# Attention of a decoder block: a new order of score, turned-score and value products in each tile's step

## The chip, the cores and the metric

The kernel runs on one core of one Trainium2 chip. The metric is the device time of one execution in microseconds (us), as the median of several executions. A step is one pass of the attention over a tile of 128 tokens. Engines are called PE (matrix products), DVE (vector), ACT (activations), POOL (general purpose) and SP (which issues the transfers).

## The reference

A decoder block on `x` (16, 64, 256) with a context of the same shape, in three parts: a recurrent layer of projections with ternary weights, a convolution and scans; then a cross-attention; then a gated feed-forward layer in 8-bit floats. The change is in the second part. There each of the 16 batch entries of 64 tokens by 256 columns is taken as 64 channels by 256 positions, so that two batch entries make one tile of 128 rows. Cut to what matters:

```python
q, k, v = Wq @ h + bq, Wk @ c + bk, Wv @ c + bv     # (b, 64, 256) each
q, k = rope(q), rope(k)                             # 8 heads of 8 channels
s = einsum('bhdq,bhdk->bhqk', q, k) / sqrt(8)       # 256 x 256 per head
o = einsum('bhqk,bhdk->bhdq', softmax(s), v)
x = x + Wo @ o + bo
```

`h` is the normalised output of the first part, `c` the context.

## The kernel before, in words

The 1024 tokens are NT = 8 tiles. Step j of the attention (j = 0 to 7) finishes tile j and prepares the tiles after it. A tile has two batch entries (b) of eight heads; eight heads are two groups (hg) of four, so u = 2b + hg counts four groups per tile. A group's four heads lie in four strips of 32 partitions of the stacks `qst` and `kst`, and they form two pairs, heads 0 and 1 and heads 2 and 3.

For each group the products are made twice. `scores` (L1429, products at L1442) makes queries by keys, a head of 128 x 512 in PSUM bank 0 or 1, only to find each query's largest score: DVE's `maxima` (L1097, L1103) reduces each bank. These maxima are transposed on PE (`maxima`, L1475, L1482), copied by ACT (L677, L682) and sent by SP (L327) as one more row into `qst`. `turned` (L1446, products at L1456) then makes keys by queries with the maximum already taken off, a pair of heads in banks 2 and 3 or 4 and 5, and ACT's `exps` (L684, L688) writes their exponentials, 128 x 1024 in one instruction, to one of four buffers `pt`. `weigh` (L1460, L1469) multiplies the exponentials of a group's four heads by the values, in four strips of 32 columns of PE, over the two halves k of the key positions, into bank 6, with a column of ones for the sum. In the step of tile j, scores are those of tile j + 1 and turned scores those of tile j.

Bank 7 serves all else in turn. Each use is a PE product and a reader, and `take` (L1355) makes PE wait until the last reader is done: `values` (read by ACT, L674), `maxima` (ACT), `project_qk` (L1359, L1373: queries or keys of tile j + 3, read by DVE's `cossin`, L1002, L1007), `divide` (L1486, L1492: transposes the value products that ACT's `weighted`, L690, L694, copied from bank 6; DVE's `divide`, L1107, divides by the sums), `back` (L1496, L1500, read by ACT, L700) and `output` (L1503, L1506, read by DVE's `residual`, L1119, L1122).

Each engine runs its instructions in the order in which the code issues them, and waits on semaphores: `s_full` and `s_read` (a score bank is written, is read), `t_full` and `e_ok` (turned scores, exponentials), `pv_ok` (a group's value products). The order is written out by hand in one `step` per engine: SP L357, POOL L508, ACT L709, DVE L1146, PE L1521. A score product waits for the reduction two before it, a turned pair for the exponential two before it. Step 0 is written out, steps 1 to 4 are a loop with two steps in its body, steps 5 to 7 are written out with less in them (`last` = 3, 2, 1): no tile is left to project in 5 to 7 and none to score in 7. PE's order in a step before is:

```python
turned(i, c, u, 0)       # heads 0 and 1
scores(i, c + 1, u, 0)   # heads 0 and 1 of the next tile
turned(i, c, u, 1)       # heads 2 and 3
weigh(i, c, u - 1)       # or the last group of tile j - 1
scores(i, c + 1, u, 1)
```

for u = 0 to 3, with the uses of bank 7 between them. After step 7 come the last group's value products, the two divides of the last tile (`divide(NT - 1, 0)` and `divide(NT - 1, 1)`) and the feed-forward layer, a chain of PE, ACT and DVE. New tiles reach the stacks by POOL (`rotate`, `low`), ACT (`high`, L655) and then SP: `keys` (L307), `queries` (L318), each after a turned product of the tile whose place they take, and `context` (L333), the context tile that `project_qk` reads.

Of the kernel before, what the change touches and what calls it, by code (L numbers as in the profile page):

```python
# [18 lines left out]
P = 128  # L19
TOK, D = 1024, 256  # L20
# [42 lines left out]
def decoder(nc, x, ctx, w_in, w_dt, w_x, w_out, chan, norm_w, att_qk, att_w, att_b, rope, ident, w_gate, w_lin, out):  # L63
# [4 lines left out]
    with ExitStack() as es:  # L68
# [79 lines left out]
        pt = [xc[:, i // 2, 2 * (i % 2):2 * (i % 2) + 2] for i in range(4)]  # L148
# [387 lines left out]
        def _(act):  # L536
# [196 lines left out]

# [53 lines left out]
        def _(dve):  # L787
# [358 lines left out]
            def step(i, c, last=9):  # L1146
# [7 lines left out]

                if last > 3:
# [4 lines left out]
                if last == 1:  # L1160
                    variances(*FSPAN[0])
# [19 lines left out]
                more(3, 1)  # L1181

# [45 lines left out]
            divide(NT - 1, 0)  # L1228
# [15 lines left out]
        def _(pe):  # L1244
# [184 lines left out]
            def scores(i, c, u, pair):  # L1429

                j, slot, b, hg = 2 * i + c, c % 2, u // 2, u % 2
                if hg == 0 and pair == 0:
                    pe.wait_ge(k_in[slot][b], 16 * 3 * (i + c // 2 + 1))
                    pe.wait_ge(st_in[slot][b], 16 * 4 * (i + c // 2 + 1))
                for e in range(2):
                    n = 16 * j + 4 * u + 2 * pair + e
                    g = 2 * pair + e
                    head = slice(32 * g, 32 * g + 32)
                    if not (isinstance(n, int) and n < 2):
                        pe.wait_ge(s_read, n - 1)  # L1440
                    for q in range(2):
                        last = pe.matmul(ps[:, e, q * D:(q + 1) * D], qst[slot][head, b, hg, q * P:(q + 1) * P],  # L1442
                                         kst[slot][head, b, hg, :], start=True, stop=True)
                    last.then_inc(s_full, 1)

            def turned(i, c, u, q):  # L1446

                j, slot, b, hg = 2 * i + c, c % 2, u // 2, u % 2
                if hg == 0 and q == 0:
                    pe.wait_ge(m_in[slot][b], 16 * (i + c // 2 + 1))  # L1450
                if not (isinstance(j, int) and 8 * j + 2 * u + q < 2):
                    pe.wait_ge(e_ok, 8 * j + 2 * u + q - 1)
                for k in range(2):
                    for g in (2 * q, 2 * q + 1):
                        head = slice(32 * g, 32 * g + 32)
                        last = pe.matmul(ps[:, 2 + g, k * D:(k + 1) * D], kst[slot][head, b, hg, k * P:(k + 1) * P],  # L1456
                                         qst[slot][head, b, hg, :], start=True, stop=True)
                last.then_inc(t_full, 1)

            def weigh(i, c, u):  # L1460
                j, slot, b, hg = 2 * i + c, c % 2, u // 2, u % 2
                if u == 0:
                    pe.wait_ge(v_read, j + 1)
                if hg == 0 and not (isinstance(j, int) and 2 * j + b == 0):
                    pe.wait_ge(o_read, 2 * j + b)
                pe.wait_ge(e_ok, 8 * j + 2 * u + 2)
# [244 lines left out]
```

## Time and profile before

| | |
|---|---|
| median of 3 runs | 336.35 us (336.17 to 337.71) |
| the profiled execution | 337.21 us |
| its span, first to last instruction | 335.3 us |
| busy in the span: DVE | 273.9 us (82%) |
| PE | 231.3 us (69%) |
| ACT | 170.6 us (51%) |
| POOL | 123.8 us (37%) |
| mean granted TensorE clock | 0.876 of 2.4 GHz |

A busy PE is not PE at its peak, since products overlap. A timeline row gives a start, a length, the engine, the line, output and inputs (in the program's names, under which `xpp` stands for the stacks, `xc` for `pt`, `dtt` for the values), a count of neighbouring instructions that were merged and, in brackets, the idle time before it with what ended it. The length of a merged row reaches from the first start to the last end.

### The profile page before, as it was taken

The page shows a single profiled execution, that of the slowest core. Times are in us where ns is not written, and L with a number is a line of the kernel's source. Part 1 is how long each engine was busy: PE and PEld are TensorE (multiplying, and loading weights), DVE is VectorE, ACT ScalarE, POOL GpSimd, SP SyncE. Part 2 cuts the span into 40 slices and gives each one's busy share as a digit, 9 for nine tenths or more (in the row PEclk, how much of TensorE's full clock was granted, in tenths as well). Part 3 has the DMA queues.
Part 4 walks back from the last instruction along what each step waited for, and adds up shares of the span by engine and source line. Part 5 has one row for each costly group of instructions (what it writes and reads, how often), then busy time and mean ns, then how long its engine had stood idle before and what let it go on. Part 6 is the DMA issues. An engine that isn't in the chain of part 4 may idle for free. (4 is left out here: it accounts for less than half of the span.)

```text
span 335.3 us, 6046 instructions
## 1 busy us (share of the span) xinstructions
PE 231.3 (69%) x2026; PEld 125.9 (38%) x2026; DVE 273.9 (82%) x502; ACT 170.6 (51%) x256; POOL 123.8 (37%) x145
## 2 busy tenths in 40 slices
PE   0495079194775950208397989898979888887995
PEld 0444024041263420006223444343434434345994
DVE  4798999999988899998976688888787878836564
ACT  1494129636202475131003577575757687695553
POOL 6942926844630174466404232313131720010000
PEclk9999669878997895556955699999999999999999
DMA  7930000018004100000110111111111111000011
GB/s 225 401 103 1 0 2 0 2 66 309 0 0 130 47 0 0 16 0 20 42 51 0 43 27 56 43 42 40 40 40 40 32 40 38 2 3 0 32 34 63
DMA packets 14895, 17.05 MB, mean 51 GB/s; under 512 B 2568, under 2 KB 12824, under 8 KB 14872
## 3 DMA queue, kind: packets, MB, share of 16 engines
q1 hardware_dynamic: 14872, 16.75, 15.3%
q8 instruction: 13, 0.21, 0.3%
q14 instruction: 10, 0.08, 0.1%
HBM read 10.30 MB, written 1.05 MB: 34 GB/s over the span
## 5 line engine op out<-in xcount | busy, mean ns | idle before, releaser
L1103 DVE TENSOR_REDUCE mx<-ps 128x2 f16<-128x512 f32 x128 | 82.1, 687 | 16.2 <-PE ps L1442 15.5
L688 ACT ACTIVATE xc<-ps 128x1024 f32<-128x1024 f32 x64 | 63.7, 1026 | 27.0 <-PE ps L1456 26.9
L1442 PE MATMUL ps<-xpp 32*128 32x256 f16 x256 | 38.5, 295 | 10.4 <-DVE mx L1103 9.8
L1469 PE MATMUL ps<-xc,dtt 128*32 128x256 f32 x512 | 36.0, 392 | 0.1
L1373 PE MATMUL ps<-xmw,attqk 128*64 128x256 f32 x64 | 21.5, 468 | 17.4 <-DVE taps L1007 16.4
L1335 PE MATMUL ps<-xq,W 128*128 128x512 bf16 x96 | 24.9, 423 | 12.3 <-issue 8.9
L1327 PE MATMUL ps<-xpp,taps 128*128 128x512 f32 x48 | 24.2, 661 | 4.3 <-ACT xc L583 4.3
L473 POOL TENSOR_TENSOR taps<-taps 128x256 f32<-128x256 f32 x16 | 11.7, 733 | 40.8 <-DVE taps L1007 40.8
L1442 PEld LDWEIGHTS ps<-xpp 32*128 32x128 f16 x256 | 11.5, 95 | 38.5 <-DVE mx L1103 25.7
L1456 PE MATMUL ps<-xpp 32*128 32x256 f16 x256 | 23.9, 281 | 0.2 <-ACT xc L688 0.2
L418 POOL TENSOR_TENSOR bb<-da,cc 128x512 f32<-128x512 f32 x8 | 13.4, 1681 | 24.6 <-DVE da L968 24.6
L1373 PE MATMUL ps<-taps,attqk 128*64 128x256 f32 x64 | 21.5, 468 | 0.0
L1335 PEld LDWEIGHTS ps<-xq,W 128*128 128x128 bf16 x96 | 10.0, 107 | 26.3 <-issue 13.3
L485 POOL TENSOR_TENSOR xpp<-taps,xpp 128x256 f16<-128x256 f32 x16 | 10.7, 671 | 24.0 <-ACT xpp L663 24.0
L1469 PEld LDWEIGHTS ps<-xc,dtt 128*32 128x32 f32 x512 | 16.0, 110 | 9.0 <-issue 4.4
L1373 PEld LDWEIGHTS ps<-xmw,attqk 128*64 128x64 f32 x64 | 8.9, 161 | 25.7 <-DVE taps L1007 16.8
L1007 DVE TENSOR_TENSOR taps<-ps,ropet 128x512 f32<-128x512 f32 x16 | 11.0, 687 | 7.7 <-PE ps L1373 7.7
L1219 DVE TENSOR_TENSOR uu<-ps,uu 128x1024 fp8e4<-128x1024 f32 x8 | 9.8, 1225 | 9.0 <-ACT uu L760 6.6
L446 POOL TENSOR_TENSOR bb<-bb,amb 128x512 f32<-128x512 f32 x8 | 11.3, 1445 | 15.3 <-ACT bb L597 15.3
L682 ACT ACTIVATE xpp<-ps 4x512 f16<-4x512 f16 x16 | 9.3, 578 | 15.0 <-PE ps L1482 14.9
L532 POOL TENSOR_TENSOR frs<-fve,nhalf 128x1 f32<-128x1 f32 (+1 forms) x3 | 2.6, 874 | 38.5 <-DVE fve L1144 38.5
L1327 PEld LDWEIGHTS ps<-xpp,taps 128*128 128x128 f32 x48 | 9.9, 213 | 17.9 <-issue 17.9
(162 smaller groups left out, 543.5 us busy)
## 6 DMA issues: line engine op xcount, KB each, us to landing
xpp<-xpp SPq DMA_DIRECT2D x96, 32.0 KB, 1.9
W<-w_x SPq DMA_DIRECT2D x1, 2048.0 KB, 13.1
W<-w_gate SPq DMA_DIRECT2D x1, 2048.0 KB, 7.4
X<-x_in SPq DMA_DIRECT2D x2, 512.0 KB, 5.0
W<-w_dt SPq DMA_DIRECT2D x1, 1024.0 KB, 8.5
W<-w_lin SPq DMA_DIRECT2D x1, 1024.0 KB, 9.9
X<-ctx_in SPq DMA_DIRECT2D x1, 1024.0 KB, 6.6
taps<-X SPq DMA_DIRECT2D x8, 128.0 KB, 2.0
```

The lines of the kernel that those rows point to most:

```text
L418: pool.tensor_tensor(bb[:, ct], da[:, ct], cc[:, ct], ALU.mult).then_inc(y_ok, 1)
L446: pool.tensor_tensor(dst[:, ct], dst[:, ct], amb[:], ALU.mult).then_inc(done, 1)
L473: pool.tensor_tensor(rot[qk], tqk[qk][:, 0], tqk[qk][:, 1], ALU.add).then_inc(qk_add[qk], 1)
L688: act.activation(pt[2 * (u % 2) + q], ps[:, 2 + 2 * q:4 + 2 * q, :], ACT.Exp).then_inc(e_ok, 1)
L1007: dve.tensor_tensor(tqk[qk], ps[:, bank, :].rearrange("p (a t) -> p a t", a=2), ropet[:], ALU.mult).then_inc(qk_read[qk], 1)
L1103: dve.tensor_reduce(mx[b][:, hg, :, 2 * pair + e], ps[:, e, :].rearrange("p (q k) -> p q k", q=2), AX, ALU.max, negate=True).then_inc(s_re ...
L1327: last = pe.matmul(ps[:, CONV[h] + ct % 2, :], taps[:, ct, k], xpp[:, h, ct, :, k:k + T], start=k == 0, stop=k == 3)
L1335: last = pe.matmul(dst, w3(first, k, n, slice(c0 + ct * P, c0 + ct * P + P)), xq[:, h, k, :], start=k == 0, stop=k == CT - 1)
L1373: last = pe.matmul(ps[64 * k:64 * k + 64, bank, r * D:(r + 1) * D], attqk[:, k, qk, r], src, start=True, stop=True)
L1442: last = pe.matmul(ps[:, e, q * D:(q + 1) * D], qst[slot][head, b, hg, q * P:(q + 1) * P], kst[slot][head, b, hg, :], start=True, stop=True)
L1456: last = pe.matmul(ps[:, 2 + g, k * D:(k + 1) * D], kst[slot][head, b, hg, k * P:(k + 1) * P], qst[slot][head, b, hg, :], start=True, stop ...
L1469: last = pe.matmul(ps[32 * g:32 * g + 32, 6, hg * D:(hg + 1) * D], vst[slot][:, b, k, GRP * hg + g, :], pt[2 * (u % 2) + g // 2][:, g % 2, ...
```

## The change

In a step, PE's work comes in eight slots, two per group u. A slot begins with a turned pair, now heads 2 and 3 first, then heads 0 and 1. The scores of the next tile stand beside it, from the other pair: first two turned products, then the first product of one head, two turned products, the second product of that head, and after that the second head. The value products of the group before are cut in two, key half 0 in a group's first slot and key half 1 in its second. `pt` has eight buffers, so that an exponential waits for value products of the step before; the four new ones lie in `pp` and `hh`, which are free by then. A slot ends with one use of bank 7. In order of slots 0 to 7 these are `values`, `maxima` of (j, 1), `project_qk` of keys, `divide` of (j - 1, 1), `back`, `maxima` of (j + 1, 0), `output` and `project_qk` of queries; `divide` of (j, 0) closes the step, where before it stood early in the next one. ACT's and DVE's orders follow. SP's and POOL's code is as it was. The core of the diff:

```diff
-        pt = [xc[:, i // 2, 2 * (i % 2):2 * (i % 2) + 2] for i in range(4)]
+        spare = lambda a, i: a[:].rearrange("p c b t -> p (c b t)")[:, i * 2 * HN:(i + 1) * 2 * HN].rearrange(
+            "p (g t) -> p g t", g=2)
+        pt = [xc[:, i // 2, 2 * (i % 2):2 * (i % 2) + 2] for i in range(4)] + [spare(pp, 0), spare(pp, 1), spare(hh, 0),
+                                                                              spare(hh, 1)]
...
             def exps(j, u, q):
-                act.wait_ge(t_full, 8 * j + 2 * u + q + 1)
-                if not (isinstance(j, int) and 4 * j + u < 2):
-                    act.wait_ge(pv_ok, 4 * j + u - 1)
-                act.activation(pt[2 * (u % 2) + q], ps[:, 2 + 2 * q:4 + 2 * q, :], ACT.Exp).then_inc(e_ok, 1)
+                act.wait_ge(t_full, 8 * j + 2 * u + (1 - q) + 1)
+                if not (isinstance(j, int) and j < 1):
+                    act.wait_ge(pv_ok, 4 * j + u - 3)
+                act.activation(pt[2 * u + q], ps[:, 2 + 2 * q:4 + 2 * q, :], ACT.Exp).then_inc(e_ok, 1)
...
-                exps(j, 0, 0)
+                exps(j, 0, 1)
                 if last > 2:
                     high(0, i, c + 2)
+                values(i, c)
+                exps(j, 0, 0)
                 maxima(i, c, 1)
-                exps(j, 0, 1)
-                values(i, c)
+                exps(j, 1, 1)
                 if not first:
                     weighted(j - 1, 1)
                 exps(j, 1, 0)
-                exps(j, 1, 1)
+                exps(j, 2, 1)
+                if not first:
+                    back(j - 1)
                 exps(j, 2, 0)
-                exps(j, 2, 1)
                 if last > 1:
                     maxima(i, c + 1, 0)
+                exps(j, 3, 1)
                 weighted(j, 0)
-                if not first:
-                    back(j - 1)
-                exps(j, 3, 0)
-                exps(j, 3, 1)
                 if last > 3:
                     high(1, i, c + 3)
+                exps(j, 3, 0)
...
                 if last > 3:
                     stats(j + 3)
                     dve.wait_ge(n_st, j + 4)
-                if not first:
-                    divide(j - 1, 0)
...
                 more(1, 0)
+                if last > 3:
+                    cossin(1, j + 3)
+                more(1, 1)
                 if not first:
                     divide(j - 1, 1)
-                more(1, 1)
-                if last > 3:
-                    cossin(1, j + 3)
                 more(2, 0)
                 more(2, 1)
-                if last > 3:
-                    cossin(0, j + 3)
                 more(3, 0)
                 if not first:
                     residual(j - 1)
                 more(3, 1)
+                if last > 3:
+                    cossin(0, j + 3)
+                divide(j, 0)
...
-            divide(NT - 1, 0)
             divide(NT - 1, 1)
...
-            def turned(i, c, u, q):
+            def turned(i, c, u, q, beside):
...
+                first = score(i, c + 1, u, 2 * (1 - q)) if beside else iter(())
                 for k in range(2):
                     for g in (2 * q, 2 * q + 1):
                         head = slice(32 * g, 32 * g + 32)
                         last = pe.matmul(ps[:, 2 + g, k * D:(k + 1) * D], kst[slot][head, b, hg, k * P:(k + 1) * P],
                                          qst[slot][head, b, hg, :], start=True, stop=True)
+                    scored = next(first, None)
                 last.then_inc(t_full, 1)
-
-            def weigh(i, c, u):
+                if beside:
+                    scored.then_inc(s_full, 1)
+                    scores(i, c + 1, u, 1 - q, (1,))
+
+            def weigh(i, c, u, k):
...
                 for u in range(4):
-                    turned(i, c, u, 0)
-                    if u == 0 and not first:
-                        divide(j - 1, 0)
-                    if u == 3 and last > 3:
-                        project_qk(0, i, c + 3)
-                    if last > 1:
-                        scores(i, c + 1, u, 0)
-                    turned(i, c, u, 1)
+                    before = (i, c, u - 1) if u else (i, c - 1, 3)
+                    turned(i, c, u, 1, last > 1)
+                    if u or not first:
+                        weigh(*before, 0)
+                    if u == 0:
+                        values(i, c)
+                    if u == 1 and last > 3:
+                        project_qk(1, i, c + 3)
+                    if u == 2 and not first:
+                        back(j - 1)
+                    if u == 3 and not first:
+                        output(j - 1)
+                    turned(i, c, u, 0, last > 1)
+                    if u or not first:
+                        weigh(*before, 1)
...
-                    if u == 3 and not first:
-                        output(j - 1)
-                    if u:
-                        weigh(i, c, u - 1)
-                    elif not first:
-                        weigh(i, c - 1, 3)
-                    if last > 1:
-                        scores(i, c + 1, u, 1)
...
+                    if u == 3 and last > 3:
+                        project_qk(0, i, c + 3)
+                divide(j, 0)
...
-            weigh(2, 3, 3)
+            weigh(2, 3, 3, 0)
+            weigh(2, 3, 3, 1)
...
             turn_x3(0, 0)
-            divide(NT - 1, 0)
             divide(NT - 1, 1)
```

## Rows read from the trace of the kernel before

**Rows 1.** Windows: the engines' busy time (PE PEld DVE ACT POOL) in three stretches, then clock, DMA share, GB/s.
```profile
180.00:190.00 10.00, 8.84 (x66) 4.22 (x66) 6.46 (x14) 5.08 (x8) 2.64 (x4) 0.50 0.09 27
226.76:243.33 16.57, 14.37 (x172) 7.07 (x170) 13.56 (x27) 11.26 (x17) 4.73 (x7) 1.00 0.14 41
264.53:278.72 14.19, 12.22 (x152) 5.86 (x150) 11.47 (x21) 10.57 (x15) 5.84 (x3) 1.00 0.13 36
```
**Rows 2.** Timeline of DVE, 226 to 244 us: start, length, line, tiles, [idle before <-releaser].
```profile
226.76 0.69 DVE L1007 TENSOR_TENSOR taps<-ps,ropet 128x512 f32<-128x512 f32 x1 [1.08 <-PE ps L1373]
227.37 1.28 DVE L1103 TENSOR_REDUCE mx<-ps 128x2 f16<-128x512 f32 x2
228.56 0.47 DVE L1122 SCALAR_TENSOR_TENSOR R<-ps,bo,R 128x256 f32 x1
229.56 1.29 DVE L1103 TENSOR_REDUCE mx<-ps 128x2 f16<-128x512 f32 x2 [0.52 <-PE ps L1442]
...
233.64 1.29 DVE L1103 TENSOR_REDUCE mx<-ps 128x2 f16<-128x512 f32 x2 [0.24 <-PE ps L1442]
234.85 0.40 DVE L1000 TENSOR_SCALAR xmw<-R,nmv,nrs 128x256 f32 x1
...
237.41 1.29 DVE L1103 TENSOR_REDUCE mx<-ps 128x2 f16<-128x512 f32 x2 [0.47 <-PE ps L1442]
...
240.96 1.29 DVE L1103 TENSOR_REDUCE mx<-ps 128x2 f16<-128x512 f32 x2 [0.46 <-PE ps L1442]
243.33 0.69 DVE L1007 TENSOR_TENSOR taps<-ps,ropet 128x512 f32<-128x512 f32 x1 [1.08 <-PE ps L1373]
```
**Rows 3.** Timeline of PE, 225 to 233 us.
```profile
225.63 0.43 PE L1373 MATMUL ps<-xmw,attqk 128*64 128x256 f32 x1
...
226.64 0.28 PE L1442 MATMUL ps<-xpp 32*128 32x256 f16 x2
226.66 0.28 PE L1456 MATMUL ps<-xpp 32*128 32x256 f16 x2
...
227.50 0.70 PE L1506 MATMUL ps<-cc,attw 128*128 128x256 f32 x2 [0.46 <-DVE taps L1007]
228.13 1.07 PE L1469 MATMUL ps<-xc,dtt 128*32 128x256 f32 x16
229.14 0.39 PE L1442 MATMUL ps<-xpp 32*128 32x256 f16 x4
...
229.73 0.66 PE L1492 MATMUL ps<-identf,cc 128*128 128x128 f32 x4
230.32 0.39 PE L1442 MATMUL ps<-xpp 32*128 32x256 f16 x2
...
232.04 0.33 PE L1482 MATMUL ps<-identh,mx 128*4 128x128 f16 x3 [0.73 <-DVE cc L1114]
232.16 0.42 PE L1469 MATMUL ps<-xc,dtt 128*32 128x256 f32 x3
```
**Rows 4.** Timeline of ACT: an exponential and the wait that ends before it.
```profile
227.17 1.02 ACT L688 ACTIVATE xc<-ps 128x1024 f32<-128x1024 f32 x1 [0.63 <-PE ps L1456]
```
**Rows 5.** Timeline of SP's queue: the key copies and the next context copy.
```profile
227.16 1.76 SPq L316 DMA_DIRECT2D xpp<-xpp  x3
...
232.14 0.53 SPq L337 DMA_DIRECT2D taps<-X  x1
```
**Rows 6.** DMA issues of the page: the context copies, count, KB each, us to landing.
```profile
taps<-X SPq DMA_DIRECT2D x8, 128.0 KB, 2.0
```
**Rows 7.** Timeline of PE: first turned scores of steps 0, 1 and 7, and the last divide.
```profile
181.44 0.63 PE L1456 MATMUL ps<-xpp 32*128 32x256 f16 x8
...
197.07 0.39 PE L1456 MATMUL ps<-xpp 32*128 32x256 f16 x4
...
290.79 0.28 PE L1456 MATMUL ps<-xpp 32*128 32x256 f16 x2
...
305.17 0.65 PE L1492 MATMUL ps<-identf,cc 128*128 128x128 f32 x4 [0.68 <-DVE cc L1114]
```

More of the change, by code:

```diff
@@ L1153, in more @@
                         maxima(j + 1, u, pair)
+                if last == 1:
+                    variances(*FSPAN[0])
                 if last > 3:
@@ L1157, in step @@
                     dve.wait_ge(n_st, j + 4)
-                if not first:
-                    divide(j - 1, 0)
-                if last == 1:
-                    variances(*FSPAN[0])
                 more(0, 0)
@@ L1427, in values, with score, scores @@
                 last.then_inc(v_full, 1)
-            def scores(i, c, u, pair):
+            def score(i, c, u, g):
                 j, slot, b, hg = 2 * i + c, c % 2, u // 2, u % 2
-                if hg == 0 and pair == 0:
+                if hg == 0 and g == 0:
                     pe.wait_ge(k_in[slot][b], 16 * 3 * (i + c // 2 + 1))
                     pe.wait_ge(st_in[slot][b], 16 * 4 * (i + c // 2 + 1))
[L1435 to L1443, printed above, removed]
+                n = 16 * j + 4 * u + g
+                head = slice(32 * g, 32 * g + 32)
+                if not (isinstance(n, int) and n < 2):
+                    pe.wait_ge(s_read, n - 1)
+                for q in range(2):
+                    yield pe.matmul(ps[:, g % 2, q * D:(q + 1) * D], qst[slot][head, b, hg, q * P:(q + 1) * P],
+                                    kst[slot][head, b, hg, :], start=True, stop=True)
+            def scores(i, c, u, pair, es=range(2)):
+                for e in es:
+                    for last in score(i, c, u, 2 * pair + e):
+                        pass
                     last.then_inc(s_full, 1)
-            def turned(i, c, u, q):
+            def turned(i, c, u, q, beside):
                 j, slot, b, hg = 2 * i + c, c % 2, u // 2, u % 2
-                if hg == 0 and q == 0:
+                n = 2 * u + 1 - q
+                if hg == 0 and q == 1:
                     pe.wait_ge(m_in[slot][b], 16 * (i + c // 2 + 1))
-                if not (isinstance(j, int) and 8 * j + 2 * u + q < 2):
-                    pe.wait_ge(e_ok, 8 * j + 2 * u + q - 1)
+                if not (isinstance(j, int) and 8 * j + n < 2):
+                    pe.wait_ge(e_ok, 8 * j + n - 1)
+                first = score(i, c + 1, u, 2 * (1 - q)) if beside else iter(())
                 for k in range(2):
@@ L1457, in turned @@
                                          qst[slot][head, b, hg, :], start=True, stop=True)
+                    scored = next(first, None)
                 last.then_inc(t_full, 1)
-            def weigh(i, c, u):
+                if beside:
+                    scored.then_inc(s_full, 1)
+                    scores(i, c + 1, u, 1 - q, (1,))
+            def weigh(i, c, u, k):
                 j, slot, b, hg = 2 * i + c, c % 2, u // 2, u % 2
[L1462 to L1466, printed above, removed]
-                for k in range(2):
-                    for g in range(GRP):
-                        last = pe.matmul(ps[32 * g:32 * g + 32, 6, hg * D:(hg + 1) * D],
-                                         vst[slot][:, b, k, GRP * hg + g, :],
-                                         pt[2 * (u % 2) + g // 2][:, g % 2, k * D:(k + 1) * D],
-                                         start=k == 0, stop=k == 1)
-                last.then_inc(pv_ok, 1)
+                if k == 0:
+                    if u == 0:
+                        pe.wait_ge(v_read, j + 1)
+                    if hg == 0 and not (isinstance(j, int) and 2 * j + b == 0):
+                        pe.wait_ge(o_read, 2 * j + b)
+                    pe.wait_ge(e_ok, 8 * j + 2 * u + 2)
+                for g in range(GRP):
+                    last = pe.matmul(ps[32 * g:32 * g + 32, 6, hg * D:(hg + 1) * D],
+                                     vst[slot][:, b, k, GRP * hg + g, :],
+                                     pt[2 * u + g // 2][:, g % 2, k * D:(k + 1) * D],
+                                     start=k == 0, stop=k == 1)
+                if k == 1:
+                    last.then_inc(pv_ok, 1)
             def maxima(i, c, b):
@@ L1538, in step @@
                         maxima(i, c + 1, 0)
[L1539 to L1552 removed]
+                    if u == 3 and last > 3:
+                        project_qk(0, i, c + 3)
+                divide(j, 0)
             step(0, 0)
             with pe.Fori(0, 2) as i:
[L1556 to L1557 removed]
+                bank7[0] = (nm_read, 4 * i + 1)
                 step(i, 1)
                 step(i, 2)
[L1560 removed]
+            bank7[0] = (nm_read, 9)
             step(2, 1, 3)
```

10 lines of the change are left out of this document (1 added, 9 removed).

## Prediction

> **What bounds the kernel now.** I began with the windows [rows 1]. In a whole step of the loop, from one `cossin` to the same one a tile later, 16.57 us pass; DVE is busy for 13.56 of them, PE for 14.37 (with products that overlap), ACT for 11.26, all at the full clock of 2.4 GHz (1.00). No engine is full, so the next view is the timeline of the fullest, DVE [rows 2]. It stops in five places of that step, each time for PE: 0.52, 0.24, 0.47 and 0.46 us ahead of a pair of reductions and 1.08 us ahead of `cossin`, 2.77 us in all. PE's timeline [rows 3] shows what it did instead: the value products of a group hold it from 228.13 to 229.14, only then come the scores, and the reduction starts at 229.56. PE waits for DVE too: 0.46 us for `cossin` and 0.73 us for the divide's reader, before it may use bank 7 again. ACT waited 0.63 us for turned scores [rows 4], so it is not what others wait for. The attention is a ring of PE and DVE, and a new order can give back at most those 2.77 us a step, in the two steps without projections at most 14.19 less 11.47, or 2.72 us [rows 1].
>
> **Prices.** All by starts, from [rows 2, 3]. A pair of reductions frees DVE after 1.19 us (227.37 to 228.56) and ends after 1.28, so an instruction frees it about 0.09 before its end. Scores to reduction: 0.42 (229.14 to 229.56). From the start of a bank's reduction to the next score product in that bank: 0.76 (229.56 to 230.32); the second bank 0.60 later, at 1.36. Two score products of one head: 0.22, as four merged ones span 0.39 and one lasts 0.28, so 0.11 each. `project_qk`: 1.01 to the next product, 1.13 to `cossin` (225.63, 226.64, 226.76). `output`: 0.63 to the next product, 0.70 long, so 0.71 to `residual`. `divide` on PE: 0.59 and 0.66, so 0.69 to the reciprocal. Transposed maxima: 0.12 (232.04 to 232.16). A reader's end to the next use of bank 7: 0.05 (227.45 to 227.50).
>
> **The change, part by part.** *Turned scores beside scores of the other pair.* Scores and turned scores of different pairs start 0.02 us apart and last 0.28 each already (226.64 and 226.66 in [rows 3]), so the pairing as such makes nothing faster on the path; it takes some 0.2 us of lone turned products off PE per group, which I count as nothing. It adds a wait: the second half of a turned pair now stands behind the first score product, which waits for a reduction. Behind it on PE are the second head, the value half and the use of bank 7; ACT's exponential waits for it. ACT's idle time covers that; without the cover see the third rival.
>
> *Value products in halves.* Sixteen records span 1.07 us; three that start nearly together span 0.42 [rows 3], so one lasts about 0.38 and the four rounds of them start (1.07 - 0.38) / 3 = 0.23 apart. Four rounds are 0.92, and the scores start 0.09 after that. No row shows a half. From below it is two rounds, 0.46; from above two rounds, plus the 0.15 in which the last round runs out (0.38 - 0.23) and the 0.17 in which the f16 products before it do (0.28 - 0.11): 0.78. I take 0.55, the two rounds and the 0.09 that the whole group shows.
>
> *Eight buffers.* They take away the exponentials' wait for the value products of two groups before. No stop of ACT rests on that wait alone in the rows; it counts as nothing, but without it halving would be dear.
>
> *New order of bank 7 and of DVE.* With DVE as the clock I ask at each place whether PE is in time. A slot's first scores go out 0.76 after the reductions of the slot before began and are ready 0.42 later, at 1.18, just as DVE comes free at 1.19. So an ordinary slot has no stop, and five places remain in steps 1 to 4:
> (a) `cossin` of the keys, slot 2. From the start of slot 1's reductions: second head at 1.36, its products 0.22, half 0.55, projection to `cossin` 1.13: 3.26. DVE is through with that pair (1.19), `normalise` (0.40 - 0.09) [rows 2] and slot 2's pair (1.28) at 2.78. Stop 0.48.
> (b) Slot 6's reductions. From the start of slot 4's: second head of slot 5 at 1.36, 0.22, 0.55, maxima 0.12, scores ready 0.42 later: 2.67, against 1.19 + 1.28 = 2.47. Stop 0.20.
> (c) `residual`. On the same scale slot 6's second head goes at 1.19 + 1.36 = 2.55, 0.22 and 0.55 later `output`, 0.71 later `residual`: 4.03, against 2.67 + 1.28 = 3.95. Stop 0.08.
> (d) `cossin` of the queries. From `output`: slot 7 at 0.63, both heads 0.44, half 0.55, 1.13: 2.75. DVE: `residual` at 0.71, 0.47 - 0.09 for it, a pair 1.28: 2.37. Stop 0.38.
> (e) The divide that now closes the step: 0.05 after `cossin` ends on PE, 0.69 to the reciprocal. Stop 0.74. The next step's scores follow 0.59 after that divide's start, and DVE has the divide's reader and the statistics to do meanwhile: no stop there.
> Together 1.88 in place of 2.77, so 0.89 less: 15.68 us a step.
>
> In steps 5 and 6 (a) and (d) are gone, and with no projection behind it (e) too. (b) and (c) stay, 0.28, and `divide` of slot 3, which ACT's copy of bank 6 now holds, about 0.3 (estimated: one copy and one exponential between). Some 0.7 of 2.72 remains: 14.19 becomes 12.2.
>
> Step 0 runs its first part at 1.2 GHz (0.50) [rows 1], where PE sets the pace in either order; I give it no gain. It now holds tile 0's first divide, 0.05 + 0.59 = 0.64 longer.
>
> In the tail the last divide waits 0.68 us for the reader of the one before it [rows 7], which the change puts ahead of the last value products: 0.68 + 0.59 saved, less about 0.4 for two halves and for the variances that now stand behind that divide on DVE: 0.9.
>
> *Other queues.* SP's copies of the next keys wait for the last turned pair of a step. It now starts, by (d) and (e), 0.44 + 0.55 + 1.13 + 0.69 + 0.05 + 0.59 = 3.45 before the step's end, and is done 0.5 later. From those copies to the context copy SP took 4.98 us [rows 5], and that copy lands in 2.0 [rows 6]: 4.0 us into the next step. The projection of slot 2 comes at about 4.8 (start of slot 1's reductions at 2.67, and 2.13 by (a)), so 0.8 is in hand. POOL works on the queries after the moved `cossin` instead of in mid-step; it is busy for 4.73 of 16.57 us [rows 1], and the copies that need its result wait for slot 3 anyway. Both cost nothing.
>
> **The sum.** From the first turned score of step 1 to that of step 7: 290.79 - 197.07 = 93.7 us [rows 7]; after, 4 x 15.68 + 2 x 12.2 = 87.1, saved 6.6. Less 0.64 in step 0, and 0.9 in the tail: 6.9 us. The profiled execution took 337.21, 0.86 over the median, so 330.3 for such a one and 329.5 for the median. At 0.46 a half, the halves on the path (four a step in steps 1 to 4, two in 5 and 6) give back 20 x 0.09 = 1.8 more: 327.7.
>
> **Rivals.** *First: each change of shape on PE runs dry.* A half then costs 0.78: 20 x 0.23 = 4.6 us more, 334.1. For it: the change doubles the number of times that PE goes from strips of rows to strips of columns and back. Against it: 0.09 after the whole group is all that the row shows [rows 3]. The Trainium skill, TensorEngine Tiling (Array Packing), Key Properties, speaks for this rival: changing the tiling mode, as against the tile, drains the engine; by that rule the time would be this rival's, and the 0.09 does not bear the rule out at its full price.
>
> *Second: the stops only move.* If PE loses 0.18 us more than I reckon on each of the five ways, the 2.77 us are there again; steps 5 and 6 and the tail then pay for the longer step 0: about 336. For it: (d) and (e) put projection, `cossin`, divide and reader in one line at the seam.
>
> *Third, slower: ACT's exponentials come late and PE stops for them.* A value half needs the exponential of one slot before: turned pair to exponential 0.51 [rows 3, 4], 1.02 for it, 1.53. The half that needs it comes a slot (15.68 / 8 = 1.96) and 0.44 later, at 2.40, so ACT may be late by 0.87. Beside eight exponentials ACT has 3.1 us of copies a step (11.26 - 8 x 1.02), two of which now stand between neighbours. This decides once ACT is over 0.87 + 0.89 = 1.76 late in one slot of each step; at 2.5 late, a step loses 1.63, so steps 1 to 4 are 0.74 longer than now, steps 5 and 6 0.36 shorter (1.99 - 1.63), and with step 0 and tail the time is 336.35 + 3.0 - 0.7 + 0.6 - 0.9 = 338.4. Against it: ACT is idle for a third of the step [rows 1].
>
> *Fourth, better: the halves at 0.46 and a step 0 that gains as well,* by up to 2 us: 325.7.
>
> **How the numbers follow.** Forecast 0.46, first rival 0.20, fourth 0.08: all are over 0.5% faster (1.7 us, about what a measurement of this kernel can tell from no change), 0.74. Second 0.12, third 0.14. Likeliest 329.5; the forecast's own range is 327.5 to 332. The range reaches from the fourth rival, at 325.5, past the first to the second, at 336.5, and leaves out the slower case and edges.
>
> **What would show it.** In the changed profile a loop step of 15.7 us between two like `cossin`; five stops of DVE near 0.48, 0.20, 0.08, 0.38 and 0.74, the largest ahead of the reciprocal; halves followed by the next product after 0.55; steps 5 and 6 at 12.2. Halves of 0.8 would be the first rival, PE waiting for exponentials ahead of value products the third. A step of 16.5 with other stops would prove the forecast wrong.

## The result, and the profile after

The change makes the kernel slower: 375.09 us (median of 10 runs, 371.38 to 378.94) beside 336.34 us for the kernel before (10 runs), a ratio of 1.110 with a 95% interval of 1.106 to 1.115. Ratios, here and below, compare the fast executions of each kernel, without those that are over 1.5% above its fastest. The prediction was 329.5 us. The profiled execution took 375.84 us.

First the cores view, and then the windows of one whole step, in the columns of [rows 1]:

```profile
core 0: 374.0 us, clock 0.794
```
```profile
230.41:254.33 23.92, 19.77 (x176) 7.90 (x168) 13.89 (x27) 11.28 (x17) 4.76 (x7) 0.71 0.10 28
```

This step takes 23.92 us in place of 16.57 (the steps before and after it, by the same `cossin`, 23.09 and 20.72), and DVE and ACT have about the same work as before (13.89 and 11.28 us, against 13.56 and 11.26). What is new is the granted clock: 0.71 over the step, where the kernel before has 1.00. The loss lies in the attention. From the first turned score of step 1 to that of step 7, in the timeline of PE, which answers to [rows 7]:

```profile
198.13 0.28 PE L1462 MATMUL ps<-xpp 32*128 32x256 f16 x2
...
322.99 0.39 PE L1462 MATMUL ps<-xpp 32*128 32x256 f16 x4
```

124.9 us pass where 93.7 did, 31.1 more. Step 7 and what follows it take 374.0 - 322.99 = 51.0 us against 335.3 - 290.79 = 44.5, 6.5 more; the start of step 1 is 1.1 later. That is the 38.7 us by which the spans differ.

What PE waits for, from the view of waits (engine, line, what released it: us in total, times, longest):

```profile
PE ps L1479 <- ACT cc L697: 20.2, 13, 1.9
...
PE ps L1479 <- issue: 2.8, 2, 1.6
```

L1479 is the value product of `weigh`, L697 ACT's copy of bank 6 in `weighted`. The two waits put down to "issue" stand ahead of the same value half, in slot 2 of steps 5 and 6, so the stops come to 23.0 us: one in step 0 and two in each of steps 1 to 7. In the kernel before, the waits for that copy (there L694) come to 0.9 us in all. The timelines show how it comes about, first PE's (compare [rows 3]), then ACT's (compare [rows 4]), then DVE's (compare [rows 2]):

```profile
248.14 0.64 PE L1479 MATMUL ps<-hh,dtt 128*32 128x256 f32 x8
248.60 0.39 PE L1493 MATMUL ps<-identh,mx 128*4 128x128 f16 x4
248.92 0.28 PE L1462 MATMUL ps<-xpp 32*128 32x256 f16 x2
...
249.04 0.27 PE L1462 MATMUL ps<-xpp 32*128 32x256 f16 x2
249.04 0.77 PE L1441 MATMUL ps<-xpp 32*128 32x256 f16 x3
251.21 1.08 PE L1479 MATMUL ps<-xc,dtt 128*32 128x256 f32 x8 [1.39 <-ACT cc L697]
252.22 0.69 PE L1374 MATMUL ps<-xmw,attqk 128*64 128x256 f32 x1
...
261.26 1.08 PE L1479 MATMUL ps<-pp,dtt 128*32 128x256 f32 x8 [1.52 <-ACT cc L697]
```
```profile
249.10 0.59 ACT L685 ACTIVATE xpp<-ps 4x512 f16<-4x512 f16 x1
249.60 1.00 ACT L691 ACTIVATE xc<-ps 128x1024 f32<-128x1024 f32 x1
250.50 0.57 ACT L697 ACTIVATE cc<-ps 128x512 f32<-128x512 f32 x1
254.59 1.02 ACT L691 ACTIVATE xc<-ps 128x1024 f32<-128x1024 f32 x1 [3.52 <-PE ps L1462]
```
```profile
239.80 0.48 DVE L1125 SCALAR_TENSOR_TENSOR R<-ps,bo,R 128x256 f32 x1 [2.90 <-PE ps L1517]
...
243.17 0.69 DVE L1010 TENSOR_TENSOR taps<-ps,ropet 128x512 f32<-128x512 f32 x1 [1.61 <-PE ps L1374]
...
254.33 0.69 DVE L1010 TENSOR_TENSOR taps<-ps,ropet 128x512 f32<-128x512 f32 x1 [3.44 <-PE ps L1374]
```

Slot 2 begins at 248.92 with the turned pair of group 1; the scores beside it are through at 249.81 (the merged row of 249.04 lasts 0.77). Next is the first value half of group 0. Group 0 begins bank 6 anew, and the bank still holds the last groups of the tile before, which ACT must copy out first. ACT has that copy third in line: the copied maxima (0.59), the exponential of the very turned pair that PE has just sent (1.00), the copy (0.57). PE stands for 1.39 us. The same happens in slot 6 (1.52 us), where group 2 opens the other tile half. Across the stop and the slow stretch behind it ACT waits 3.52 us for the next turned pair and DVE 3.44 us for the projection: ACT and DVE are late by it too.

The stops alone are not the loss. In windows of 1 us around the one at 251.21, in the columns of [rows 1]:

```profile
249.00:250.00 1.00, 0.70 (x8) 0.14 (x8) 1.00 (x3) 1.00 (x3) 0.31 (x1) 1.00 0.00 0
250.00:251.00 1.00, 0.00 (x0) 0.00 (x0) 0.89 (x2) 1.00 (x2) 0.00 (x0) 0.91 0.01 3
251.00:252.00 1.00, 0.80 (x8) 0.20 (x8) 0.00 (x0) 0.07 (x1) 0.00 (x0) 0.50 0.31 107
252.00:253.00 1.00, 1.00 (x8) 0.53 (x6) 0.00 (x0) 0.00 (x0) 0.00 (x0) 0.50 0.08 26
253.00:254.00 1.00, 1.00 (x6) 0.24 (x2) 0.00 (x0) 0.00 (x0) 0.00 (x0) 0.50 0.00 0
254.00:255.00 1.00, 1.00 (x18) 0.30 (x16) 0.67 (x2) 0.41 (x1) 0.00 (x0) 0.88 0.00 0
```

The granted clock goes from 2.4 to 1.2 GHz (0.50) while PE stands and stays there until just past 254. The value half behind the stop takes 1.01 us to the projection (251.21 to 252.22), where in a run at the full clock it takes 0.57 (234.71 to 235.28 in e7, shown below); the projection product takes 0.69 instead of 0.43 [rows 3]. The Trainium skill, TensorE: Matmul & The Clock Gate, HAM oscillation — how this bites in real kernels, tells of a kernel whose waits between short stretches of products cost it the clock anew in every tile. This trace agrees in kind, with shorter waits than the page tells of: the windows of 10 us from 200 to 270 us show a mean clock between 0.63 and 0.84.

### The profile page after: what moved, and what is told of

It reads as the page before. It is cut to its first block and busy times, and to the rows that moved or that the text cites. A ratio compares the mean times of both kernels' runs of the same rounds, so it can differ in the third digit from the quotient of the medians.

```text
span 374.0 us, 6033 instructions
## 1 busy us (share of the span) xinstructions
PE 260.6 (70%) x2026; PEld 129.6 (35%) x2026; DVE 273.4 (73%) x502; ACT 171.8 (46%) x256; POOL 124.1 (33%) x145
## 5 line engine op out<-in xcount | busy, mean ns | idle before, releaser
L691 ACT ACTIVATE xc<-ps 128x1024 f32<-128x1024 f32 x32 | 32.6, 1020 | 43.8 <-PE ps L1462 43.5
L1441 PE MATMUL ps<-xpp 32*128 32x256 f16 x256 | 43.9, 319 | 5.2 <-DVE mx L1106 4.7
L1374 PE MATMUL ps<-xmw,attqk 128*64 128x256 f32 x64 | 26.7, 562 | 16.5 <-DVE taps L1010 16.5
L1479 PE MATMUL ps<-xc,dtt 128*32 128x256 f32 x256 | 24.0, 452 | 10.4 <-ACT cc L697 7.6
L1462 PE MATMUL ps<-xpp 32*128 32x256 f16 x256 | 29.6, 312 | 0.0
L1374 PE MATMUL ps<-taps,attqk 128*64 128x256 f32 x64 | 26.7, 562 | 0.0
L691 ACT ACTIVATE hh<-ps 128x1024 f32<-128x1024 f32 x16 | 16.2, 1012 | 16.9 <-PE ps L1462 16.9
L1479 PE MATMUL ps<-pp,dtt 128*32 128x256 f32 x128 | 14.3, 531 | 12.6 <-ACT cc L697 12.6
L1125 DVE SCALAR_TENSOR_TENSOR R<-ps,bo,R 128x256 f32 (+1 forms) x8 | 3.9, 484 | 21.4 <-PE ps L1517 21.4
L691 ACT ACTIVATE pp<-ps 128x1024 f32<-128x1024 f32 x16 | 16.4, 1024 | 6.2 <-PE ps L1462 6.2
L1503 PE MATMUL ps<-identf,cc 128*128 128x128 f32 x64 | 13.7, 351 | 4.4 <-DVE taps L1010 4.0
## 6 DMA issues: line engine op xcount, KB each, us to landing
W<-w_x SPq DMA_DIRECT2D x1, 2048.0 KB, 12.2
```

Source lines behind the costliest of these rows:

```text
L691: act.activation(pt[2 * u + q], ps[:, 2 + 2 * q:4 + 2 * q, :], ACT.Exp).then_inc(e_ok, 1)
L1374: last = pe.matmul(ps[64 * k:64 * k + 64, bank, r * D:(r + 1) * D], attqk[:, k, qk, r], src, start=True, stop=True)
L1441: yield pe.matmul(ps[:, g % 2, q * D:(q + 1) * D], qst[slot][head, b, hg, q * P:(q + 1) * P], kst[slot][head, b, hg, :], start=True, stop= ...
L1479: last = pe.matmul(ps[32 * g:32 * g + 32, 6, hg * D:(hg + 1) * D], vst[slot][:, b, k, GRP * hg + g, :], pt[2 * u + g // 2][:, g % 2, k * D ...
L1503: last = pe.transpose(ps[:, 7, n * P:(n + 1) * P], oS[b][:, hg * D + q * P:hg * D + (q + 1) * P], identf[:])
```

## The experiments

Two theories went into the first four runs: the loss is the place of ACT's copy (stops, and the clock behind them), or it is something else in the change (halves, buffers, alternation, the order of bank 7). A third, for e1, was that the clock falls because PE's work is thinner in the new order, stops or not.

### The copy ahead of the exponential: e1, e2, e3

e1 moves both copies ahead of the exponential of the same slot. e2 makes only the first edit (slot 2), e3 only the second (slot 6).

```diff
-                exps(j, 1, 1)
                 if not first:
                     weighted(j - 1, 1)
+                exps(j, 1, 1)
...
-                exps(j, 3, 1)
                 weighted(j, 0)
+                exps(j, 3, 1)
```

> The changed kernel with ACT's two copies of bank 6 (weighted) put ahead of the exponential of slots 2 and 6, nothing else. Theory A (the first half of a new bank 6 waits for that copy, which stands behind an exponential of the same slot): the two stops of PE of 1.4 to 1.9 us per step go, the clock stays at 1.00 from 195 us on, the time comes near the forecast, 325 to 333 us. Theory B (halved value products or the alternating products are what costs): over 355 us. Theory C (the clock falls because PE's work is thinner in this order, stops or not): stops gone, but stretches at 0.50 remain and the time is 345 to 370 us.

> Only the copy of tile j - 1's second batch entry goes ahead of its exponential, so that the stop in slot 2 goes and that of slot 6 stays. Theory A: about half of the loss comes back, 348 to 360 us, with one stop of PE and one stretch at 0.50 per step. Theories B and C: less than 8 us come back.

> Only the copy of tile j's first batch entry goes ahead of its exponential, so that the stop in slot 6 goes and that of slot 2 stays. Theory A: 348 to 360 us, like the other half. Theories B and C: less than 8 us come back.

e1 took 348.91 us (median of 4, 342.73 to 350.14), beside 337.38 for before on that chip; e2 362.61, a ratio of 1.067 (1.059 to 1.075); e3 356.38, 1.055 (1.047 to 1.063). e3 lies in its expected range, e1 and e2 lie above theirs. The median of e1 hides a part of what its edit gives back. The product below, the last one ahead of the attention, starts in the change at 179.59 us, but in the profiled execution of e1 (350.14 us) 8.0 us later, behind code that no edit touches:

```profile
179.59 0.58 PE L1529 MATMUL ps<-attb,attw 128*128 128x1 f32 x2 [0.79 <-DVE taps L1010]
```
```profile
187.59 0.58 PE L1529 MATMUL ps<-attb,attw 128*128 128x1 f32 x2 [0.79 <-DVE taps L1010]
```

From that product to the end of the span the kernel before takes 154.4 us, the change 194.4, e2 181.9, e3 173.5 and e1 160.7. So the two edits give back 12.5 and 20.9 us, and both together 33.7, about their sum, of the 40.0. The stops of e1 are shorter, but there are as many:

```profile
PE ps L1479 <- ACT cc L697: 8.4, 13, 1.0
```

0.6 us on average in place of 1.6: the copied maxima (0.59 us on ACT) still stand ahead of the copy.

### The copies ahead of the maxima too: e7

```diff
+                if not first:
+                    weighted(j - 1, 1)
                 maxima(i, c, 1)
                 exps(j, 1, 1)
-                if not first:
-                    weighted(j - 1, 1)
                 exps(j, 1, 0)
...
+                weighted(j, 0)
                 if last > 1:
                     maxima(i, c + 1, 0)
                 exps(j, 3, 1)
-                weighted(j, 0)
```

> The changed kernel with ACT's copies of bank 6 ahead of both the exponential and the copied maxima of their slot. Where they stood ahead of the exponential alone, PE still stopped 0.6 us twice a step, because the copied maxima (0.59 us) went first. Theory A: these stops go too, another 0.5 to 1.1 us a step, 332 to 339 us. If the rest of the loss has nothing to do with the copies: 342 to 350 us, as with the copies ahead of the exponential.

336.31 us (10 runs, 333.82 to 341.13), a ratio of 0.998 (0.995 to 1.002). Two instructions moved on ACT, with nothing else touched, take back the whole loss; from the product ahead of the attention (179.64) to the end 152.8 us pass. The copy now begins as soon as the bank's last value product is through, 0.35 us after ACT has run out of other work, and the wait has left the loop:

```profile
233.98 0.60 ACT L697 ACTIVATE cc<-ps 128x512 f32<-128x512 f32 x1 [0.35 <-PE ps L1479]
```
```profile
PE ps L1479 <- ACT cc L697: 1.3, 2, 0.7
```

The two that are left are in step 7. A step takes 16.38 us at the full clock, and from 200 us to the end the clock doesn't fall again:

```profile
236.51:252.89 16.38, 14.84 (x176) 6.25 (x168) 13.66 (x28) 11.36 (x17) 4.77 (x7) 1.00 0.14 41
```

### The stops filled: e4

e4 leaves ACT's order as the change has it and gives PE two products to do in the stop. They write to bank 7 what nothing reads.

```diff
+            def filler():
+                pe.wait_ge(*bank7[0])
+                for n in range(2):
+                    pe.matmul(ps[:, 7, :], identf[:], ropet[:].rearrange("p a d -> p (a d)"), start=True, stop=True)
...
+                    if u % 2 and not first:
+                        filler()
                     if u or not first:
                         weigh(*before, 0)
```

> The changed kernel with its stops kept, but with two idle 128 x 512 f32 products into bank 7 (about 0.85 us each at the full clock) in front of the value half of slots 2 and 6 from step 1 on: PE works where it stood still. The fillers write what nothing reads. If half of the loss is the clock that falls after each stop, the granted clock stays at 1.00 and the time is 345 to 358 us although work was added. If the stops alone are the loss, 372 to 380 us.

362.98 us, a ratio of 1.078 (1.071 to 1.085): work was added, and the kernel is some 11 us faster than the change (1.110 less 1.078 of 337). The timeline shows that the filler is longer than the stop that it fills, the windows that the clock stays:

```profile
205.18 0.68 PE L1441 MATMUL ps<-xpp 32*128 32x256 f16 x3
205.88 1.99 PE L1535 MATMUL ps<-ropet,identf 128*128 128x512 f32 x4
207.79 0.64 PE L1479 MATMUL ps<-xc,dtt 128*32 128x256 f32 x8
```
```profile
250.00:260.00 10.00, 9.71 (x102) 3.82 (x102) 7.10 (x13) 6.43 (x9) 2.12 (x3) 1.00 0.08 21
```

From the end of the scores to the value half 1.93 us pass (205.86 to 207.79) where the change has 1.40. The result fell between the two expectations: half a microsecond in each of 14 places, some 7 us, had not been reckoned with; the two fillers take 1.91 us (205.88 to 207.79) where 1.7 was expected. Three steps of e4 take 60.75 us, all at a clock of 1.00 (209.59 to 270.34, by the `cossin` of the keys), 20.25 each. The same three steps take 67.73 us in the change (207.32 to 275.05), 22.58 each, and 49.30 in e7, 16.43 each. So of the 6.15 us by which a step of the change is longer than one of e7, 22.58 - 20.25 = 2.3 are the clock, and about 1.0 more that the fillers' excess hides (0.53 in slot 2, 0.45 in slot 6); 1.39 + 1.52 = 2.9 are the stops themselves. Together 6.2, about half of it each. The split is worked out from these rows; that the clock is a part of its own is shown by the run.

### Whole groups instead of halves: e5, e6, e8

e5 issues both halves in a group's second slot, e6 both in its first; e8 is e5 with the four exponential buffers of before.

```diff
# e5
                     turned(i, c, u, 1, last > 1)
-                    if u or not first:
-                        weigh(*before, 0)
...
                     if u or not first:
+                        weigh(*before, 0)
                         weigh(*before, 1)
# e6
                     if u or not first:
                         weigh(*before, 0)
+                        weigh(*before, 1)
...
-                    if u or not first:
-                        weigh(*before, 1)
```

> The changed kernel with both key halves of a group's value products in the group's second slot, ACT's order as changed. Theory A (the loss is the meeting of a new bank 6 with ACT's copy of it, in slots 2 and 6): the products come a slot later, the copy is done by then, no stop, the clock stays up: 328 to 337 us. Theory B (halving is what costs, wherever it stands): the same, so this run alone does not part A from B. Theory D (the alternating products hold up turned scores, and exponentials come late): still over 345 us, with waits of PE for exponentials.

> The changed kernel with both halves in the group's first slot: undivided as in the kernel before, but where the changed kernel has its first half. Theory A: as slow as the changed kernel, 365 to 380 us, with stops of PE for ACT's copy of 1.4 us and more, twice a step. Theory B: near the kernel before, 330 to 345 us.

> The kernel with undivided value products in the second slot, with four buffers for exponentials as before the change in place of eight. The prediction gave the buffers no effect of their own: within 0.5% of the run with eight. If they matter: over 3 us slower, with ACT waiting for value products.

e6 took 377.99 us, a ratio of 1.124 (1.115 to 1.132), with 17.5 us of waits for the copy: whole products in the first slot are as slow as the change, so the cut into halves is not the cause, the place is. e5 took 348.72, 1.037 (1.029 to 1.044), e8 348.88, 1.030 (1.016 to 1.044): the buffers make no difference that these runs can tell. e5 missed its 328 to 337. In steps 1 to 6 it has no stop for the copy. Yet its clock fell twice, to 0.50 from 202 to 208 us and from 222.5 to 225.4, with no stop of PE over 0.80 us in the 20 us before, so a long stop for the copy is not the only thing behind which the clock falls; what brings it down there stays open.

```profile
200.00:210.00 10.00, 8.96 (x76) 3.83 (x76) 6.84 (x14) 5.76 (x9) 2.85 (x5) 0.66 0.10 33
```

A step at the full clock takes 17.46 us (226.56 to 244.02):

```profile
232.22 1.29 DVE L1106 TENSOR_REDUCE mx<-ps 128x2 f16<-128x512 f32 x2 [0.85 <-PE ps L1441]
...
236.09 0.69 DVE L1010 TENSOR_TENSOR taps<-ps,ropet 128x512 f32<-128x512 f32 x1 [0.99 <-PE ps L1374]
```

DVE stops for 0.85 us ahead of slot 6's reductions and 0.99 ahead of the queries' `cossin`. In both places a whole group of value products now stands on PE ahead of maxima or projection. In e7, with halves, the same two stops are 0.23 us and none. That halving is worth about a microsecond a step, once the copy is out of the way, is argued from two steps (17.46 and 16.38) and not shown: e5 keeps ACT's order of the change and e7 doesn't.

### The same copy, late, in the kernel before: e11

```diff
-                if not first:
-                    weighted(j - 1, 1)
                 exps(j, 1, 0)
                 exps(j, 1, 1)
+                if not first:
+                    weighted(j - 1, 1)
...
-                weighted(j, 0)
                 if not first:
                     back(j - 1)
                 exps(j, 3, 0)
                 exps(j, 3, 1)
+                weighted(j, 0)
```

> The kernel before, with one thing changed: ACT copies bank 6 behind the exponentials of the group in whose slot PE first wants that bank again, as the change has it, not ahead of them. Products, halves, buffers and the order of PE and DVE are those of before. If the place of the copy is what made the change slow (theory), PE now stops here too, for an exponential (1.0 us) and the copy (0.57) and the half microsecond before them, 1.3 to 2 us twice a step in seven steps, and the granted clock falls behind the stops: 352 to 378. Rival: only the change's other parts (halves, order of bank 7) make PE short of work there, and in the order of before the stops are covered: 336 to 342.

374.26 us, a ratio of 1.107 (1.100 to 1.114). With PE, DVE, halves and buffers all as before, the late copy alone costs as much as the change did. The copy stands behind two exponentials here, in the change behind one and the copied maxima, so the stops differ in length; that the totals agree so closely is chance. In that order part of the stops fall on the transposes of `divide` (L1492), which read the copy too:

```profile
PE ps L1492 <- ACT cc L694: 14.0, 7, 2.6
...
PE ps L1469 <- ACT cc L694: 7.0, 8, 1.7
```

### What is left in the order itself: e9, e10, e12

e9 is e7 with DVE's part of the divide that closes a step put behind the next step's statistics. e10 is e7 without the alternation. e12 is e9 with four buffers.

```diff
# e9
-                if last == 1:
-                    variances(*FSPAN[0])
                 if last > 3:
                     stats(j + 3)
-                    dve.wait_ge(n_st, j + 4)
+                if not first:
+                    divide(j - 1, 0)
+                if last == 1:
+                    variances(*FSPAN[0])
+                if last > 3:
+                    dve.wait_ge(n_st, j + 4)
...
-                divide(j, 0)
+                if last == 1:
+                    divide(j, 0)
# e10
-                first = score(i, c + 1, u, 2 * (1 - q)) if beside else iter(())
...
-                    scored = next(first, None)
...
-                    scored.then_inc(s_full, 1)
-                    scores(i, c + 1, u, 1 - q, (1,))
+                    scores(i, c + 1, u, 1 - q)
```

> e7_copies_before_maxima, with one thing moved: DVE reads the divide that closes a step not at the step's end but at the start of the next one, behind the statistics of the new tile and ahead of the wait for their square root; PE issues it where it did. e7 has a stop of DVE of 0.75 us ahead of that reciprocal and one of 0.24 behind the statistics in each of steps 1 to 4, and some 0.4 us of statistics that could fill the first. If those two stops are on the path (theory), about 0.4 + 0.24 a step go, 0.6 x 4 = 2.6 us: 333 to 334.5 beside 336.3 of e7. Rival: the stop only moves to the next place at which DVE waits for PE (the scores of the next step's first slot, which PE can send only 0.59 us behind its divide, and the values, which now wait longer for bank 7): within 1 us of e7, 335.5 to 337.

> e7_copies_before_maxima without the alternation: a slot sends the whole turned pair and then the two heads of scores, in place of one in between the other; places, halves, buffers and the order of bank 7 stay. If the alternation is worth nothing on the path, as the prediction had it: within 1 us of e7, 335.5 to 337.5. Rival: turned products alone take some 0.2 us of PE ahead of the scores in each of 56 slots, and a third or more of that lies on the path: 340 or above. Second rival, better: the alternation holds the turned pair behind a score bank's wait and so delays the exponential; without it 333 to 335.

> e9_divide_behind_statistics (334.4) with the four exponential buffers of before in place of eight; the halves stay. An exponential then waits for the second value half of two groups before. That half ends about 0.45 us into the time in which its turned pair is at work, and the exponential starts 0.5 us behind the turned pair at the earliest, so the wait should be over as it begins. Theory (place of the copies and not the buffers is what counts): 333.5 to 335.5, no difference. Rival (the prediction's sentence that halving would be dear without the eight): ACT's exponentials come half a microsecond late in half of the slots and the value halves with them, 338 or above.

e9 took 334.4 us, a ratio of 0.989 (0.984 to 0.994), about 1% faster than the kernel before. e10 took 336.63, 0.996 (0.992 to 0.999), which overlaps e7's interval, and from the product ahead of the attention to the end it takes 152.6 us against 152.8: the alternation gains nothing that these runs can tell. e12 took 332.36, 1.1 under its expected range, 0.986 (0.982 to 0.990), which overlaps e9's: four buffers do as well as eight, so halving doesn't need them. A step of e12, and stops of DVE in the step before it:

```profile
236.51:252.34 15.83, 14.56 (x176) 6.16 (x168) 13.66 (x28) 11.23 (x17) 4.77 (x7) 1.00 0.15 42
```
```profile
230.67 0.26 DVE L1112 RECIPROCAL rec<-ps 128x16 f32<-128x16 f32 x1 [0.42 <-PE ps L1506]
...
231.41 1.29 DVE L1105 TENSOR_REDUCE mx<-ps 128x2 f16<-128x512 f32 x2 [0.15 <-PE ps L1444]
...
236.51 0.69 DVE L1009 TENSOR_TENSOR taps<-ps,ropet 128x512 f32<-128x512 f32 x1 [0.70 <-PE ps L1377]
```

Against e7, the stop ahead of the reciprocal went from 0.75 to 0.42 us, the one behind the statistics is gone, and only 0.15 of it came back ahead of the next reductions.

## Why the prediction was wrong, and where it was right

**The step that failed** is "*Value products in halves*", and with it the walk through the five places. The prediction let a value half go as soon as the second score head was out, 0.22 us after it. It priced what a half holds up and asked what a half waits for only once, in the third rival, and there only for the exponential. It passed over the wait for `o_read` that stands in `weigh`, next to that for the exponential. The change brings the opening of a new bank 6 forward by a slot and puts ACT's copy behind the exponential of that same slot. Both are in the diff, and the rows of before had the price: 0.51 from turned pair to exponential, 1.02 for it [rows 4], and 0.57 to 0.6 for the copy, in ACT's timeline of before:

```profile
234.72 0.60 ACT L694 ACTIVATE cc<-ps 128x512 f32<-128x512 f32 x1
...
241.14 0.57 ACT L694 ACTIVATE cc<-ps 128x512 f32<-128x512 f32 x1
```

That is 2.1 us in all from the start of the turned pair, against 0.9 us of products on PE to cover it (248.92 to 249.81 in the change): a stop of 1.2 us, measured at 1.39 and 1.52. The prediction did put a price on that copy once, 0.3 us ahead of the divide in steps 5 and 6, as the copy whose result PE needs; it missed that PE also needs the bank which the copy frees. "ACT waited 0.63 us for turned scores [rows 4], so it is not what others wait for" and "No stop of ACT rests on that wait alone in the rows" both looked at ACT's waits, not at who waits for ACT. And the sum had no term for the clock behind a stop.

**The third rival** had the sign and the engine, not the instruction: the value halves wait for ACT, but for the copy, not for the exponential. Its argument against itself, that ACT is idle for a third of the step, is no argument: ACT idles for 12.6 of 23.92 us in the changed step as well, and PE still waits for it, since the copy stands at the wrong place in ACT's order. And its price, 338.4, had no term for the clock, which is about half of the loss.

**The other terms** can be read from e7, where the stops for the copy are gone from the loop. Its profiled execution took 334.31 us, 2.0 under its median; the terms are read as lengths within the trace. The timeline of DVE over one step of e7, with its stops, then that of PE with a half ahead of the projection and the first turned scores of steps 1 and 7:

```profile
226.86 0.48 DVE L1125 SCALAR_TENSOR_TENSOR R<-ps,bo,R 128x256 f32 x1 [0.39 <-PE ps L1517]
...
228.68 0.69 DVE L1010 TENSOR_TENSOR taps<-ps,ropet 128x512 f32<-128x512 f32 x1
230.12 0.26 DVE L1113 RECIPROCAL rec<-ps 128x16 f32<-128x16 f32 x1 [0.75 <-PE ps L1503]
...
231.53 1.29 DVE L1106 TENSOR_REDUCE mx<-ps 128x2 f16<-128x512 f32 x2 [0.25 <-DVE nst L991]
...
236.51 0.69 DVE L1010 TENSOR_TENSOR taps<-ps,ropet 128x512 f32<-128x512 f32 x1 [0.66 <-PE ps L1374]
...
241.70 1.29 DVE L1106 TENSOR_REDUCE mx<-ps 128x2 f16<-128x512 f32 x2 [0.23 <-PE ps L1441]
```
```profile
197.28 0.28 PE L1462 MATMUL ps<-xpp 32*128 32x256 f16 x2
...
234.71 0.64 PE L1479 MATMUL ps<-xc,dtt 128*32 128x256 f32 x8
235.28 0.43 PE L1374 MATMUL ps<-xmw,attqk 128*64 128x256 f32 x1
...
288.35 0.39 PE L1462 MATMUL ps<-xpp 32*128 32x256 f16 x4
```

- The five stops: (a) 0.66 to 0.76 where 0.48 was forecast, (b) 0.23 for 0.20, (c) 0.39 for 0.08, (d) none for 0.38, (e) 0.75 for 0.74. The stop of 0.25 for the statistics was not foreseen. Together about 2.3 us against 1.88, and the step 16.4 against 15.68. The size, not the mechanism, was off here: the 15.68 is nearly reached (15.83 in e12) once e9's edit shortens (e) and hides the statistics. For steps without the copy's stops the second rival, that the stops only move, was the nearest to e7's time.
- A half: 0.55 was taken; 0.46 is measured ahead of the maxima (248.14 to 248.60 in the change) and 0.57 ahead of the projection (234.71 to 235.28). The first rival, 0.78, falls. The drain at a change of tiling mode in the Trainium skill, TensorEngine Tiling (Array Packing), Key Properties, is not to be seen at such a price in either row.
- "Turned scores beside scores" at nothing: right (e10). "Eight buffers" at nothing: right as far as e8 and e12 can tell; "without it halving would be dear": wrong (e12).
- Step 0 at 0.64 longer: from the `bo` instruction on DVE to the first turned score of step 1 it is 15.45 us before (181.62 to 197.07) and 16.94 in e7 (180.34 to 197.28), so 1.5 longer.
- Steps 5 and 6 at 12.2: 12.7 each in e7, by its first turned scores. The tail 0.9 shorter: 0.45 (44.05 us from the first turned score of step 7 on, against 44.51); two waits for the copy, 0.57 and 0.71 us, remain in step 7.
- Together: steps 1 to 6 take 91.07 us (197.28 to 288.35) against 93.72, so 2.65 saved where 6.6 was forecast, and with step 0 and the tail 1.6 in place of 6.9. With the copy in the right place the new order gains a little; the medians (336.31 and 336.51) can't tell that from nothing.

## What to carry to other kernels

When a product is moved forward, list every wait in front of it and ask of each releaser where it stands in its own engine's order, not how busy that engine is. An engine that is idle for half of a step can still hold up the ring if the one short instruction that others need is queued behind a long one. And price a stop of PE at more than its length where the rows show the granted clock falling behind it, as here behind 9 of 15 stops.

## What the hardware showed that was not expected

A stop of 1.39 us on PE was followed by about 3 us at 1.2 GHz, in a stretch that had run at 2.4 GHz and did so again from 255 us. Of the 15 stops for the copy in the change, 1.2 to 1.9 us long, nine were followed by such a fall, which lasted 3 to 14 us. Others were not; the stop of 1.51 us that ends at 273.25 lies in this window at the full clock:

```profile
270.00:280.00 10.00, 8.22 (x102) 3.38 (x100) 7.64 (x15) 6.02 (x9) 2.64 (x4) 1.00 0.12 35
```

The stops of 0.80 us for `cossin` in e7 stand in windows with the clock at 1.00, while in e5 the clock fell with none longer. Which stops bring the clock down is not settled by these runs. Two products that compute nothing of use, put into the stops, kept the clock at 1.00 from 200 us on and made the kernel some 11 us faster, although they lengthened each stop by half a microsecond.
